# A two-layer graph network: weights of a unit loaded in eight slices, and the sums cleared half a tile later

### Which function is being tuned?

```python
def _L0_gnn_ref(x, edge_index, edge_type, weight, root, bias, w_gate, b_gate):
    out = x @ root + bias
    for r in range(weight.shape[0]):                       # 8 types
        mask = (edge_type == r).astype(x.dtype)
        sums = segment_sum(msgs * mask[:, None], dst, num_segments=n)
        cnt = segment_sum(mask, dst, num_segments=n)
        mean = sums / jnp.maximum(cnt, 1.0)[:, None]
        out = out + mean @ weight[r]
    u = out
    z = jnp.concatenate([u, x], axis=1) @ w_gate + b_gate
    return jnp.tanh(u) * z + x * (1.0 - z)

x = _layernorm(x + _L0_gnn_ref(...))
x = _layernorm(x + relu(segment_sum(norm * (x @ W)[src], dst) + b))
```

### Which lines change?

The load of a unit becomes eight transfers of 256 KB, one for each slice, each with its own semaphore for each buffer. Slice k is issued when max(0, k - 1) tiles of unit n - 1 are done, so slices 0 and 1 at once and then one behind each tile. ACT waits for the slice that it rounds. In the opening the slices of unit 1 and the tiles of x take turns on SP. Two step numbers on either side of the sums' place move: counting ends at step 217 and not 216, `start_sums` stands at step 219 and not 218, and run 0 begins at step 229 and not 227.

```diff
-COUNT_FROM, COUNT_TO = 151, 216
-RUN0_FROM, RUN0_TO = 227, 313
+COUNT_FROM, COUNT_TO = 151, 217
+RUN0_FROM, RUN0_TO = 229, 313
 RUN1_FROM, RUN1_TO = 324, 397
 TURN_STEP = 398
-SUMS0_STEP, SUMS1_STEP = 218, 321
+SUMS0_STEP, SUMS1_STEP = 219, 321
...
-        w0_in = [sem(f"w0_in{k}") for k in range(KT)]
-        w_in = [sem(f"w_in{b}") for b in range(2)]
+        w_in = [[sem(f"w_in{b}_{k}") for k in range(KT)] for b in range(2)]
...
-            def load_w(raw, b, weight, h):
-
-                for c in range(2):
-                    rows = weight[c * (D // 2):(c + 1) * (D // 2), h * HW:(h + 1) * HW]
-                    sp.dma_start(raw[:, c * (KT // 2):(c + 1) * (KT // 2), :],
-                                 rows.rearrange("(k p) n -> p k n", p=P)).then_inc(w_in[b], 16)
+            def load_slice(b, k, weight, h):
+                sp.dma_start(wraw[:, b, k, :], weight[k * P:(k + 1) * P, h * HW:(h + 1) * HW]).then_inc(w_in[b][k], 16)
 
             def load_unit(n, b, weight, h):
-                sp.wait_ge(gemm_done, (n - 1) * NT)
-                load_w(wraw[:, b, :, :], b, weight, h)
+                for k in range(KT):
+                    sp.wait_ge(gemm_done, (n - 1) * NT + max(0, k - 1))
+                    load_slice(b, k, weight, h)
...
-            load_w(wraw[:, 1, :, :], 1, w_rel[1], 0)
-            for t in range(4, NT):
-                load_x(t)
+            for k in range(KT):
+                load_slice(1, k, w_rel[1], 0)
+                if 1 <= k < NT - 3:
+                    load_x(3 + k)
...
                 if 0 <= k < KT:
-                    if k == 0:
-                        act.wait_ge(w_in[b], i * 32 + 32)
+                    act.wait_ge(w_in[b][k], 16 * (i + j + 1))
                     w_high(k, whi[:, b, :, :], wraw[:, b, :, :])
```

More of the change, by code:

```diff
@@ L443, in load_x @@
                 sp.dma_start(XIN[0:rows, t % 2, :], x[t * P:t * P + rows, :]).then_inc(x_in[t % 2], 16)
-            def first_unit(k):
-                sp.dma_start(wraw[:, 0, k, :], w_rel[0][k * P:(k + 1) * P, 0:HW]).then_inc(w0_in[k], 16)
             load_x(0)
@@ L450, in _ @@
             for k in range(KT):
-                first_unit(k)
+                load_slice(0, k, w_rel[0], 0)
             for i, a in enumerate((src, dst, edge_type)):
@@ L499, in _ @@
             for k in range(KT):
-                sp.dma_start(wraw[:, 1, k, :], w_gate[k * P:(k + 1) * P, HW:D]).then_inc(w0_in[k], 16)
+                sp.dma_start(wraw[:, 1, k, :], w_gate[k * P:(k + 1) * P, HW:D]).then_inc(w_in[1][k], 16)
             load_u(2)
@@ L643, in _ @@
             pool.wait_ge(gemm_done, (UNITS_Y + 4) * NT)
-            pool.wait_ge(w0_in[KT - 1], 32)
+            pool.wait_ge(w_in[1][KT - 1], 8 * (UNITS_Y + 6))
             for h in range(2):
@@ L1041, in _ @@
                     x_high(1)
-                act.wait_ge(w0_in[k], 16)
+                act.wait_ge(w_in[0][k], 16)
                 w_high(k, whi[:, 0, :, :], wraw[:, 0, :, :])
@@ L1057, in gate_high @@
                 for k in range(KT):
-                    act.wait_ge(w0_in[k], 32)
+                    act.wait_ge(w_in[1][k], 8 * (UNITS_Y + 6))
                     w_high(k, whi[:, 1, :, :], wraw[:, 1, :, :])
```

### What did one profiled run look like?

How to read it: one execution, slowest core, us unless ns; L and a number is a source line. 1 busy time by engine, 2 the same in 40 slices (tenths; PEclk the granted TensorE clock), 3 DMA queues, 4 the chain that set the end, 5 groups by cost and what they waited for, 6 DMA issues and landing times.

```text
span 1689.3 us, 23419 instructions
## 1 busy us (share of the span) xinstructions
PE 1617.4 (96%) x7947; PEld 1309.3 (78%) x7947; DVE 1120.2 (66%) x1873; ACT 669.2 (40%) x1219; POOL 690.5 (41%) x641
## 2 busy tenths in 40 slices
PE   8999999999999999789999999889899899999997
PEld 7888888888777777578888888667677678888886
DVE  4866565565366676547877774777778676566486
ACT  3211111111288888435655552555545442121100
POOL 1001777777400000137777761777677361000000
PEclk9999999999999999989999999999999999999999
DMA  6313434442321212437677755677767474435643
GB/s 240 129 50 119 126 94 120 147 124 70 104 88 38 82 38 88 168 126 242 200 238 247 210 190 180 184 229 202 225 199 230 118 292 163 149 119 179 241 163 113
DMA packets 111208, 264.57 MB, mean 157 GB/s; under 512 B 20422, under 2 KB 20662, under 8 KB 110960
## 3 DMA queue, kind: packets, MB, share of 16 engines
q0 software_dynamic: 38256, 104.17, 21.6%
q1 hardware_dynamic: 38880, 87.69, 15.3%
q10 hardware_dynamic: 33952, 71.20, 11.3%
HBM read 199.49 MB, written 77.86 MB: 164 GB/s over the span
## 4 chain that ended last, share of the span: by engine, by line
PE 68%; POOL 14%; issue 7%; DVE 4%; DMA 3%; ACT 3%; DVEq 1%; another core or an unknown queue 0%; SPq 0%; ACTq 0%; POOLq 0%
PE PG L705 42%; POOL records L592 12%; PE PG L851 6%; PE PG L825 5%; PE PG L916 5%; PE PM L717 3%; PE PM L728 2%; PE PM L729 2%; POOL XLO L654 1%; DMA RAW<-y,REC 1%; ACT TALLY L1015 1%; DMA edge_count<-WORK 1%; PE PM L746 1%; PE PM L811 0%; PE PM L834 0%
## 5 line engine op out<-in xcount | busy, mean ns | idle before, releaser
L705 PE MATMUL PG<-WHI,XHI 128*128 128x512 f32 x1600 | 638.3, 399 | 19.1 <-DVE WLO L1182 17.6
L705 PE MATMUL PG<-WLO,XHI 128*128 128x512 f32 x1600 | 627.5, 392 | 3.1 <-issue 3.0
L705 PE MATMUL PG<-WHI,XLO 128*128 128x512 f32 x1600 | 628.1, 393 | 2.5 <-issue 2.4
L705 PEld LDWEIGHTS PG<-WHI,XHI 128*128 128x128 f32 x1600 | 303.3, 190 | 86.3 <-DVE WLO L1182 18.2
L705 PEld LDWEIGHTS PG<-WHI,XLO 128*128 128x128 f32 x1600 | 302.6, 189 | 69.7 <-issue 5.4
L705 PEld LDWEIGHTS PG<-WLO,XHI 128*128 128x128 f32 x1600 | 303.3, 190 | 64.3 <-issue 3.5
L966 ACT ACTIVATE STAGE<-PG 128x512 f32<-128x512 f32 x200 | 118.5, 593 | 436.2 <-PE PG L705 399.5
L1182 DVE TENSOR_TENSOR WLO<-WRAW,WHI 128x512 fp32r<-128x512 f32 x176 | 120.7, 691 | 235.2 <-ACT WHI L959 208.3
L631 POOL DMA_INDIRECT WORK<-y,REC x184 | 206.7, 1124 | 105.9 <-issue 47.9
L631 POOL DMA_INDIRECT RAW<-y,REC x184 | 206.9, 1124 | 74.2 <-issue 48.6
L592 POOL DMA_INDIRECT records<-RREC,IDX x160 | 210.0, 1313 | 61.0 <-issue 43.7
(11 more groups left out here) (258 smaller groups left out, 2265.8 us busy)
## 6 DMA issues: line engine op xcount, KB each, us to landing
y<-STAGE ACTq DMA_DIRECT2D x200, 256.0 KB
WRAW<-in_L_gnn_weight_dram SPq DMA_DIRECT2D x30, 1024.0 KB
EDGE_ROWS<-edge_rows POOLq DMA_DIRECT2D x10, 1000.0 KB
WORK<-y SPq DMA_DIRECT2D x15, 512.0 KB, 3.9
WRAW<-in_L_gnn_w_gate_dram SPq DMA_DIRECT2D x6, 1024.0 KB
WORK<-x SPq DMA_DIRECT2D x10, 512.0 KB, 4.8
WORK<-in_x_dram SPq DMA_DIRECT2D x9, 512.0 KB, 3.5
XROWS<-in_x_dram SPq DMA_DIRECT2D x9, 512.0 KB
```

Source lines behind the costliest of these rows:

```text
L705: last = pe.matmul(PG[:, bank, :], lhs[:, k, t * P:(t + 1) * P], rhs[:, j % 2, k, :], start=(k == 0 and n == 0), stop=(k == KT - 1 and n = ...
```

### How fast was the old version?

| | us |
|---|---|
| median of 3 runs | 1677.79 |
| profiled execution | 1691.28 |
| its span, first to last instruction | 1689.3 |
| PE busy | 1617.4 (96%) |
| DVE busy | 1120.2 (66%) |
| POOL busy | 690.5 (41%) |
| ACT busy | 669.2 (40%) |
| mean granted TensorE clock | 0.986 |
| moved by DMA | 264.57 MB, mean 157 GB/s |

### What did the forecast say?

PE's matmuls were taken to bound the kernel, POOL run 1. 17.4 + 3.5 + 6 = 26.9 us took the profiled 1691.3 to 1664.4; less 13.5 for plain runs, 1650.9 us, range 1644 to 1657 (wide range 1640 to 1663).

### Faster or slower?

Run time went down by 1.2%.

The changed kernel takes 1657.75 us (median of 4 runs, 1656.22 to 1659.54) where the kernel before takes 1677.38 us beside it: a ratio of 0.9879 (95% interval 0.9862 to 0.9896), 20 us or 1.2% faster. Measured again later it was 1653.92 against 1677.92 us, a ratio of 0.9859 (0.9839 to 0.9879), 24 us. The forecast was 1650.9 us, 27 us faster, from 1677.8.

What follows compares the result with a forecast made beforehand.

Steps and rivals of the forecast that it cites:

- Term 1: Clearing of the sums: PE's 15.0 us wait for WLO goes and the clock recovers 2.4 us; 17.4 us.
- What is late next: After the clearing: the bias copy ends at 725.2, PE's first message pair comes at 732.7; 7.5 us to spare.
- Run 0 costed at nothing: Run 0 with 84 half tiles instead of 86 for 92 pairs: POOL has 20 us to spare, cost nothing.
- (c): Weight bursts in run 0: PE shows nothing of them, so spreading them is worth 0 to 1 us.
- Term 2: Start of run 1: last y store to first gather falls from 7.2 to 3.7 us; 3.5 us, bounds 0 and 4.5.
- Term 3: Run 1: POOL's idle spells behind three weight bursts, 7.8 us too much, mostly go; 6 us, bounds 0 and 19.
- rival C: Run 1: POOL at its floor, no burst and no wait for the ring; 40 us gained, 1638 us, chance 0.08.
- Carried to the plain runs: Whole kernel: the profiled execution's 13.5 us excess over the plain median is subtracted from 1664.4, giving 1650.9 us.
- A: Only the stall goes, since POOL does not wait for the bursts; 1660.4 us, chance 0.22.
- B: The stall comes back in part because count transfer or bias are slower than the slack; 1660 or 1669 us, chance 0.06.
- D: Weight slices land late and PE waits in each of 18 units; 1724 us at 24 us a slice, chance 0.03.

Runs made afterwards that it cites:

- SUMS0_STEP alone: Kernel before with only SUMS0_STEP moved from 218 to 219, loads of 1 MB kept: 1659.48 us, ratio 0.9883; run again, 0.9901.
- four transfers at once: Changed kernel with four weight transfers of 512 KB a unit, all asked for at the unit's start: 1662.56 us, ratio 0.9903.
- halves: Kernel before with the three new step numbers and two 1 MB weight transfers, the second three tiles later: 1665.23 us, ratio 0.9926.
- eight at once: Changed kernel with all eight slices of a unit asked for at the unit's start: 1656.16 us, ratio 0.9876.
- extra traffic: Changed kernel plus an unread 256 KB memory-to-memory copy beside each slice of units 17 to 20: 1659.40 us, ratio 0.9893.
- slices and SUMS0_STEP: Changed kernel with COUNT_TO 216 and RUN0_FROM 227 as before, keeping slices and SUMS0_STEP 219: 1657.75 us, ratio 0.9891.

### Why the prediction held, and where it was off

**Term 1, 17.4 us: right.** From step 140 to 227, PE needs 317.5 and 319.2 us in the two traces of before, and 300.3 to 301.9 us in nine of the eleven traces with the new SUMS0_STEP (304.0 and 303.3 in the others; 301.1 and 300.6 in the changed kernel): 16.4 to 18.6 us less. Both halves are seen, the 15.0 us of waiting and the clock behind it (1.00 in the stretch after, 0.50 in the earlier trace rows). SUMS0_STEP alone shows that the one number does it.

**What is late next: right in kind.** The reckoned 7.5 us to spare were 9: the copy ended at 728.4, run 0 began on DVE at 737.3. The copy was done 3.2 us later than forecast. The trace was 3.4 us behind that of before at step 140, and two errors behind it nearly cancelled: the count transfer took up to 11.1 us in place of 9.6, and the bias landed sooner (DVE waited 2.60 us for it in place of 5.16).

**Run 0 costed at nothing: doubtful without the slices.** I had 20 us to spare on POOL and took the three numbers to be free. With loads of 1 MB PE waits for messages in run 0, 1.0 and 1.8 us (2.9 with four transfers at once), and every one of these waits stands two steps behind a load, at steps 242, 282 and 302. With SUMS0_STEP alone there is no such wait. The stage takes 296.7 and 298.0 us against 295.1, but 297.5 us in the first trace of before show that such a difference also comes without the new numbers, so the size is not settled. That POOL's time to spare, a mean over the whole run, hides less than its size because the ring holds only four pairs is my reading and was not tested. With timed slices the price is zero in these traces. This is where (c) of the forecast was off as well: bursts in run 0 "worth 0 to 1" would be worth 1.6 to 2.9 us once run 0 is denser. The fault is not in the sum for the change as a whole, since it brings both.

**Term 2, 3.5 us: 2.4.** From the store to the first gather it was 7.2 us with loads of 1 MB and is 4.7 to 4.9. From the rule of the Trainium skill that I set against it (DMA: Bandwidth & Descriptors, Queues, rings and completion order: turns in packets) I had reckoned under 1 us; the runs show more. The trace agrees with the rule in one point, that the store doesn't wait for the whole burst. In the second trace of before the two loads were issued at 1043.88 and 1044.29 and landed 5.3 and 8.3 us later,

```profile
DMA to landing us min/median/max: 5.3/6.8/8.3
```

so the second was still under way when the first gather began at 1051.76. What was wrong is the prediction's "as the burst ends". The wait does grow with what had been asked for ahead of the store: 7.2 us with 2.1 MB, 6.2 and 6.4 with 1.05 MB (halves and pairs), 4.7 to 4.9 with 0.52 MB, and 5.3 with 0.52 MB and more following at once (eight at once, extra traffic). The steps are uneven, about 1.5 us for the first 0.5 MB more and 0.9 us for the next 1 MB, so no rate follows from them, and why it grows so is not shown.

**Term 3, 6 us: the step that failed.** I took the idle spells behind three bursts from one trace (3.71, 3.62 and 1.36 us). That trace has as long a spell 33 us ahead of the first of these bursts, which the prediction passed over, beside the 3.48 us that it names:

```profile
1088.96 1.13 POOL L631 DMA_INDIRECT WORK<-y,REC  x1 [3.73 <-DVE SPLO L1423]
```

So two of its four spells over 3 us stand behind no burst. In the second trace (loads at 1114, 1190 and 1266 us) they are 1.4, 1.3 and 1.8 us, and all idle time beyond 0.30 us is 5.3 us and not 17.9. The slices do bring it to 0.0, as rival C had it, but there was less to remove. Over the five traces with two loads of 1 MB at once, the first trace of before left out, PE's stage from 320 to 398 takes 285.2 to 291.0 us, mean 288.2; over the four with timed slices and no extra traffic 282.5 to 284.5, mean 283.2. Of these 5.0 us, 2.4 are term 2, if a sooner start of POOL counts in full, so term 3 is 2.6 us. (POOL's idle time in the same five traces, 2.0 to 5.3 us with a mean of 3.7, says about the same.) With the forecast's term 1 that is 17.4 + 2.4 + 2.6 = 22.4 us, and the plain runs give 20 and 24. The reason given for term 3, that spread bytes come "nowhere near 409" GB/s, is not what was seen either: 407 GB/s over 2 us still occur, and POOL does not wait behind them.

**Carried to the plain runs.** The profiled execution was 13.5 us longer than the median. I wrote that these 13.5 us might lie in POOL's stage and make term 3 smaller, but took only 1.8 us off for it. The second trace, whose span is 10 us shorter, has 12 us less in that stage.

**Rivals.** A (only the stall) would be 1660.4 us; the kernel with SUMS0_STEP alone is that case, with ratios of 0.9883 and 0.9901, and the changed kernel at 0.9879 and 0.9859 lies 4 us below their mean. The intervals overlap, and with 0.9891 for slices and SUMS0_STEP the distance shrinks to under 3 us, so in plain runs it is not established that the slices add to the new SUMS0_STEP. Beside all three new numbers they bring 6.5 us by such means (0.9915 and 0.9901 against 0.9879 and 0.9859), of which the first pair of intervals overlaps and the second does not. They do add to the kernel before (0.9976, 0.9965 to 0.9988), of which part is the shorter stall; for more than that speak the traces alone, by POOL's idle time and its sooner start. The first result, 1657.75 us, lies nearer to A's 1660.4 than to the forecast's 1650.9 and just outside the 1644 to 1657 that the list of chances gives the forecast; the second, 1653.92 us, lies nearer to the forecast. That the wide range of 1640 to 1663 held is owed to term 1, which A shares. B did not come. D did not come: between the opening and the end of run 1 ACT waits for no slice. Going against the rule of the Trainium skill that spoke for D (the same page, Rules for kernel authors: transfers of 1 MiB or more) cost nothing here. The fit of 2.0 us plus bytes that the prediction takes from that page of the Trainium skill stands there under Anatomy of one DMA, for transfers issued from GpSimd; these are issued from SP. Between 85 us and the end of run 1 a slice took 7.5 us at most to land, of the 10.9 or 16.3 it had; over the whole trace it is

```profile
DMA to landing us min/median/max: 2.5/3.8/9.6
```

**Still open** is why eight slices at once do as well in plain runs (0.9876) as eight spread over the unit, when half the burst (halves, 0.9926) does no better than the whole. The trace says that POOL idles 3.0 us and yet finishes run 1 in 262.8 us; it is that of the fastest of four executions (1653.08 us, the others 1656.0 to 1656.5). The length of its calls differs between traces of equal kernels (208.7 and 211.2 us over 184 gathers in the changed one), by as much as is in question.

### What carries over to other kernels?

Look at what an in-order engine has queued behind a wait for a transfer: here one instruction of 0.69 us stood behind two transfers of 17 us together that it had no part in, and moving it ahead of them gave some four fifths or more of the gain (about 18 of 20 to 24 us), the stall and the slow clock behind it together. A stage bound by one engine's pace gives back only that engine's idle time, so add up all of that idle time, with the spells that don't fit the theory, and do it over two traces before a term rests on it. Many smaller loads with a signal each cost nothing here, where nobody waited for them, and the store that somebody did wait for was through 2.4 us sooner.

### What did the hardware show that I had not expected?

- Two profiled executions of the same kernel differ by 10 us in span (1689.3 and 1679.3), and by 12 us in the one stage where gathers, stores and PE are tightly coupled; plain medians of the same kernel agree within 0.15% (1675.6 to 1678.1).
- Doubling the bytes that are asked for beside the gathers in that stage, which raised DMA from 219 to 249 GB/s over it, left POOL's pace unchanged (266.0 and 263.5 us against 264.3).
- A store of 256 KB took 7.2 us until its waiter went on when 2.1 MB had been asked for just ahead of it on another queue, 4.8 us with 0.52 MB, and did not wait for the last of those bytes.
